# Count matrix of a graph kernel: a visit's pair of edge tiles may begin at any tile of 128 edges

## What was changed

A strip's bounds are counted in tiles of 128 edges (392 of them) and no longer in groups of 256 (196). A visit still takes two tiles, but its first tile may be any. The bounds come from the minimum and maximum of each tile, four per row of the edge list in place of two, so the table's arithmetic runs on 98 x 4 columns in place of 98 x 2, and a second matrix product spreads the maxima. `lows`, `places` and `dsts` become single arrays of one column per tile. The last row of the edge list is loaded in one piece, and the edge features are laid out with 176 rows of zeros behind the 50,000, so that the last pair of tiles can be loaded whole. The diff, cut:

```diff
-TAIL = E - (NG - 1) * GE
-SHIFT = GE - TAIL
+TAIL = E - (NQ - 1) * 512
...
-                sp.dma_start(ids[full:NQ, n, 0:GE], ap[full * 512:full * 512 + GE].rearrange("(q e) -> q e", q=1)).then_inc(loaded, 16)
-                sp.dma_start(ids[full:NQ, n, GE + SHIFT:512], ap[E - TAIL:E].rearrange("(q e) -> q e", q=1)).then_inc(loaded, 16)
+                sp.dma_start(ids[full:NQ, n, 0:TAIL], ap[full * 512:E].rearrange("(q e) -> q e", q=1)).then_inc(loaded, 16)
...
-            w = partf[:, 1, :].rearrange("q (g e) -> q g e", g=2)
-            nc.vector.tensor_reduce(gm[:, 0:2], w, AX.X, ALU.min)
-            step(nc.vector.tensor_reduce(gm[:, 2:4], w, AX.X, ALU.max))
-            for n in range(4):
+            w = partf[:, 1, :].rearrange("q (t e) -> q t e", t=4)
+            nc.vector.tensor_reduce(gm[:, 0:4], w, AX.X, ALU.min)
+            step(nc.vector.tensor_reduce(gm[:, 4:8], w, AX.X, ALU.max))
+            for n in range(8):
                 ins = nc.vector.tensor_scalar(spread[:, n, :], d["ident"][0:NQ, 0:NQ], gm[:, n:n + 1], None, ALU.mult)
...
-            step(nc.vector.tensor_scalar(tab[:, 6:7], tab[:, 4:5], -1.0, float(NG), ALU.mult, ALU.add))
-            step(nc.vector.tensor_scalar(tab[:, 0:1], tab[:, 6:7], float(NG - 2), None, ALU.min))
-            step(nc.vector.tensor_scalar(tab[:, 6:7], tab[:, 0:1], 2.0, None, ALU.add))
+            step(nc.vector.tensor_scalar(tab[:, 6:7], tab[:, 4:5], -1.0, float(NT), ALU.mult, ALU.add))
+            step(nc.vector.tensor_scalar(tab[:, 0:1], tab[:, 6:7], float(NT - 2 * GT), None, ALU.min))
+            step(nc.vector.tensor_scalar(tab[:, 6:7], tab[:, 0:1], float(2 * GT), None, ALU.add))
             step(nc.vector.tensor_tensor(tab[:, 1:2], tab[:, 6:7], tab[:, 5:6], ALU.max))
...
-            nc.tensor.matmul(row_ps[:], ones[:], spread[:], start=True, stop=True).then_inc(row, 1)
+            nc.tensor.matmul(row_ps[:], ones[:], spread[:, 0:4, :], start=True, stop=True)
+            nc.tensor.matmul(most_ps, ones[:], spread[:, 4:8, :], start=True, stop=True).then_inc(row, 1)
...
-            lo.set(entry & 255)
-            end.set(entry >> 8)
+            lo.set(entry & 511)
+            end.set(entry >> 9)
...
-                with sp.Fori(lo, end) as g:
-
-                    start.least(g * GE, E - GE)
+                with sp.Fori(lo, end, GT) as tile:
+
+                    start = bounded(nc, sp.snap(tile * P), NT * P - GE)
...
-                with dve.Fori(lo, end) as g:
-                    at, now = bass.ds(g, 1), n.value
+                with dve.Fori(lo, end, GT) as tile:
+                    t = bounded(nc, tile, NT - GT)
+                    now = n.value
                     for j in range(GT):
+                        at = bass.ds(t + j, 1)
                         dve.wait_ge(counted[j], now)
-                        nc.vector.tensor_scalar(hot_lo[:, j, :], low[:], lows[j][:, at], None, ALU.is_equal)
+                        nc.vector.tensor_scalar(hot_lo[:, j, :], low[:], lows[:, at], None, ALU.is_equal)
                         nc.vector.tensor_scalar(hot_hd[:, j, :], codes[:], shifts[:, bass.ds(w, 1)],
-                                                places[j][:, at], ALU.add, ALU.is_equal).then_inc(hots[j], 1)
+                                                places[:, at], ALU.add, ALU.is_equal).then_inc(hots[j], 1)
...
-                with pe.Fori(pe.snap(lo + 1), end):
+                with pe.Fori(pe.snap(lo + GT), end, GT):
                     visit(u, False)
...
-                    more.greatest((entry >> 8) - (entry & 255), 1)
+                    more.greatest(bounded(nc, (entry >> 9) - (entry & 511) + 1, NT) >> 1, 1)
...
+        if name == "edge_attr_128":
+            a = _np.concatenate([a, _np.zeros((NT * P - E, D), a.dtype)])
```

More of the change, by code:

```diff
@@ L82, in phase_index @@
         local = m.sb("local", [NQ, 512], I32)
[L83 to L86, removed]
+        gm = m.sb("gm", [NQ, 8])
+        spread = m.sb("spread", [NQ, 8, NQ])
+        first = m.sb("first", [NQ, NQ, 4])
+        last = m.sb("last", [NQ, NQ, 4])
         wcol = m.sb("wcol", [NQ, 1])
         ones = m.sb("ones", [NQ, NQ])
-        a = m.sb("a", [NQ, NQ, 2])
-        b = m.sb("b", [NQ, NQ, 2])
-        c = m.sb("c", [NQ, NQ, 2])
+        a = ids[:, 0, 0:4 * NQ].bitcast(F32).rearrange("q (w j) -> q w j", j=4)
+        b = ids[:, 1, 0:4 * NQ].bitcast(F32).rearrange("q (w j) -> q w j", j=4)
+        c = part[:, 0, 0:4 * NQ].bitcast(F32).rearrange("q (w j) -> q w j", j=4)
         tab = m.sb("tab", [NQ, 8])
@@ L95, in phase_index @@
         tab_ps = m.ps("tab_ps", [1, NQ])
+        most_ps = cols_ps[0:NQ, 1, 0:4 * NQ]
         padded, loaded, consts, v, floats, bounds, tp, row, done, turned = (m.sem(n) for n in (
@@ L143, in _ @@
             nc.gpsimd.memset(xall[:, KB - 1, :], 0.0).then_inc(x_zero, 1)
-            nc.gpsimd.iota(first[:], [[-2, NQ], [-1, 2]], base=NG, channel_multiplier=0,
+            nc.gpsimd.iota(first[:], [[-4, NQ], [-1, 4]], base=NT, channel_multiplier=0,
                            allow_small_or_imprecise_dtypes=True).then_inc(consts, 1)
-            nc.gpsimd.iota(last[:], [[2, NQ], [1, 2]], base=1, channel_multiplier=0,
+            nc.gpsimd.iota(last[:], [[4, NQ], [1, 4]], base=1, channel_multiplier=0,
                            allow_small_or_imprecise_dtypes=True).then_inc(consts, 1)
@@ L190, in step @@
                 dve.wait_ge(v, steps[0])
-            dve.wait_ge(loaded, 128)
+            dve.wait_ge(loaded, 96)
             nc.vector.tensor_scalar(part[:, 1, :], ids[:, 1, :], 5, None, ALU.logical_shift_right)
@@ L211, in _ @@
             dve.wait_ge(tp, 1)
-            for n, to in ((0, None), (2, d["lows"]), (3, d["places"])):
+            for n, to in ((0, d["dsts"]), (2, d["lows"]), (3, d["places"])):
                 for j in range(4):
[L215 to L219, removed]
+                    nc.vector.tensor_copy(to[:].rearrange("p (q j) -> p q j", j=4)[:, :, j], cols_ps[:, n, j * NQ:(j + 1) * NQ])
@@ L220, in _ @@
             dve.wait_ge(row, 1)
             dve.wait_ge(consts, 4)
[L222 to L227, removed]
@@ L228, in _ @@
-            step(nc.vector.tensor_tensor(b[:], c[:], last[:], ALU.mult))
-            nc.vector.tensor_reduce(tab[:, 4:5], a[:], AX.XY, ALU.max)
-            step(nc.vector.tensor_reduce(tab[:, 5:6], b[:], AX.XY, ALU.max))
-            step(nc.vector.tensor_scalar(tab[:, 6:7], tab[:, 4:5], -1.0, float(NG), ALU.mult, ALU.add))
-            step(nc.vector.tensor_scalar(tab[:, 0:1], tab[:, 6:7], float(NG - 2), None, ALU.min))
-            step(nc.vector.tensor_scalar(tab[:, 6:7], tab[:, 0:1], 2.0, None, ALU.add))
+            least = row_ps[:].rearrange("w j q -> w q j")
@@ new lines, in _ @@
+            most = most_ps.rearrange("w (j q) -> w q j", j=4)
+            nc.vector.tensor_scalar(a, least, wcol[:, 0:1], None, ALU.is_le)
+            step(nc.vector.tensor_scalar(b, most, wcol[:, 0:1], None, ALU.is_ge))
+            step(nc.vector.tensor_tensor(c, a, b, ALU.mult))
+            nc.vector.tensor_tensor(a, c, first[:], ALU.mult)
+            step(nc.vector.tensor_tensor(b, c, last[:], ALU.mult))
+            nc.vector.tensor_reduce(tab[:, 4:5], a, AX.XY, ALU.max)
+            step(nc.vector.tensor_reduce(tab[:, 5:6], b, AX.XY, ALU.max))
@@ L235, in _ @@
+            step(nc.vector.tensor_scalar(tab[:, 6:7], tab[:, 4:5], -1.0, float(NT), ALU.mult, ALU.add))
+            step(nc.vector.tensor_scalar(tab[:, 0:1], tab[:, 6:7], float(NT - 2 * GT), None, ALU.min))
+            step(nc.vector.tensor_scalar(tab[:, 6:7], tab[:, 0:1], float(2 * GT), None, ALU.add))
             step(nc.vector.tensor_tensor(tab[:, 1:2], tab[:, 6:7], tab[:, 5:6], ALU.max))
-            step(nc.vector.scalar_tensor_tensor(out=tab[:, 3:4], in0=tab[:, 1:2], scalar=256.0, in1=tab[:, 0:1],
+            step(nc.vector.scalar_tensor_tensor(out=tab[:, 3:4], in0=tab[:, 1:2], scalar=512.0, in1=tab[:, 0:1],
@@ L306, in windows @@
     nc = m.nc
-    lo, end = Held(m, eng, "lo", NG - 1), Held(m, eng, "end", NG)
+    lo, end = Held(m, eng, "lo", NT - 2 * GT), Held(m, eng, "end", NT)
     with eng.Fori(0, NWIN, 2) as w0:
@@ L318, in window_entries @@
     _, entries = nc.values_load_multi_w_load_instructions(
-        wins[0:1, bass.ds(first, count)], engines=[eng.engine], min_val=0, max_val=256 * NG + NG,
+        wins[0:1, bass.ds(first, count)], engines=[eng.engine], min_val=0, max_val=512 * NT + NT,
         skip_runtime_bounds_check_because="phase_index clamps the table to the groups there are")
@@ L367, in _ @@
         def _(sp):
-            n, start, due = Held(m, sp, "n", MOST, 1), Held(m, sp, "start", E - GE), Held(m, sp, "due", 8 * MOST, 8)
+            n, due = Held(m, sp, "n", MOST, 1), Held(m, sp, "due", 8 * MOST, 8)
             sp.sem_inc(arrived[1], 8)
@@ L379, in body @@
                     to = ring[:, bass.ds(slot, 1), :, 0:D].rearrange("p a j f -> p (a j) f")
```

(30 more changed lines are left out.)

## The program it belongs to

```python
src = jax.random.randint(k2, (50000,), 0, 3125, jnp.int32)
dst = (3125 * jax.random.uniform(k3, (50000,)) ** 2.0).astype(jnp.int32)
_o = jnp.argsort(dst, stable=True)
src, dst = src[_o], dst[_o]
edge_attr_128 = ...                                   # (50000, 128) float32
...
s   = jax.ops.segment_sum(x[src], dst, num_segments=3125)      # count matrix times x
deg = jax.ops.segment_sum(jnp.ones((50000, 1)), dst, num_segments=3125)
...
# third layer: the sum of edge features by destination
msg_in = jnp.concatenate([h[dst], h[src], edge_attr_128], axis=1)
a = jax.ops.segment_sum(msg_in @ Wm.T + bm, dst, num_segments=3125) / denom
```

## Where the time went without the edit

| what | value |
|---|---|
| median of three runs | 2595.97 us (2594.7 to 2600.52) |
| the profiled execution's own time | 2596.88 us |
| its span in the trace | 2595.0 us |
| TensorE busy over the span | 2022.8 us, 78% |
| VectorE busy over the span | 1715.5 us, 66% |
| first one-hot of the build | at 42.00 us |
| last work of the build's windows on VectorE (`most`) | at 576.19 us |
| TensorE granted clock, 70 to 560 us | 1.00 of full speed |
| mean share of DMA engines, 70 to 560 us | 0.27 |

### One profiled run, no edit

How to read it: one execution, slowest core, us unless ns; L and a number is a source line. 1 busy time by engine, 2 the same in 40 slices (tenths; PEclk the granted TensorE clock), 3 DMA queues, 4 the chain that set the end, 5 groups by cost and what they waited for, 6 DMA issues and landing times. The chain is left out here.

```text
span 2595.0 us, 38504 instructions
## 1 busy us (share of the span) xinstructions
PE 2022.8 (78%) x7982; PEld 816.1 (31%) x8092; DVE 1715.5 (66%) x3530; ACT 771.2 (30%) x1532; POOL 796.0 (31%) x854
## 2 busy tenths in 40 slices
PE   4877777766979967787876867777772888998998
PEld 2333333323436621121211211111110444544454
DVE  5877777767875559998898988889892342432112
ACT  1011222221100135555555545555451111211000
POOL 3000000000000007777777777777775000000000
PEclk8999999997998965555556556565555999999998
DMA  2222222212122210101101011111111432230200
GB/s 87 81 77 76 76 74 76 73 53 77 58 82 61 65 19 15 18 17 20 20 17 20 16 20 19 18 20 17 20 18 27 128 105 79 67 90 26 64 26 25
DMA packets 204272, 126.39 MB, mean 49 GB/s; under 512 B 34044, under 2 KB 203646, under 8 KB 204236
## 3 DMA queue, kind: packets, MB, share of 16 engines
q1 hardware_dynamic: 170758, 109.55, 14.7%
q0 software_dynamic: 25600, 13.16, 3.4%
q10 hardware_dynamic: 7878, 3.22, 0.5%
HBM read 95.69 MB, written 30.14 MB: 48 GB/s over the span
## 5 line engine op out<-in xcount | busy, mean ns | idle before, releaser
L1366 POOL DMA_INDIRECT g_parts<-heads,at_rowno x800 | 765.2, 957 | 284.0 <-issue 255.0
L1413 PE MATMUL at_s_ps<-at_none,at_identb 128*128 128x448 bf16 x700 | 371.1, 530 | 243.8 <-ACT g_parts L1452 139.9
L809 PE MATMUL g_agg<-g_AT,g_parts 128*128 (+1 forms) x2625 | 525.7, 361 | 40.5 <-PEq L874 31.4
L1414 PE MATMUL at_s_ps<-at_ajp,at_pick 12*128 12x448 bf16 x700 | 369.0, 527 | 0.0
L809 PEld LDWEIGHTS g_agg<-g_AT,g_parts 128*128 128x128 bf16 x2625 | 259.6, 100 | 298.0 <-issue 37.1
L413 DVE TENSOR_SCALAR bd_hot_hd<-bd_codes,bd_shifts,gi_places 128x800 bf16<-128x800 int16 x586 | 282.9, 483 | 0.0
L441 PE MATMUL bd_cnt_ps<-bd_hot_hd,bd_hot_lo 128*128 128x512 bf16 x477 | 182.4, 389 | 100.8 <-DVE bd_hot_hd L413 72.4
L412 DVE TENSOR_SCALAR bd_hot_lo<-bd_low,gi_lows 128x128 bf16<-128x128 int16 x586 | 147.4, 252 | 149.3 <-issue 110.9
L1452 ACT COPY at_S<-at_s_ps 128x448 f32<-128x448 f32 x350 | 181.6, 532 | 159.7 <-PE at_s_ps L1414 110.2
L1413 PEld LDWEIGHTS at_s_ps<-at_none,at_identb 128*128 128x128 bf16 x700 | 73.4, 105 | 490.8 <-ACT g_parts L1452 239.9
L1452 ACT COPY g_parts<-at_s_ps 128x448 f32<-128x448 f32 x350 | 181.0, 531 | 129.0 <-PE at_s_ps L1414 122.0
(11 more groups left out here) (346 smaller groups left out, 2026.7 us busy)
## 6 DMA issues: line engine op xcount, KB each, us to landing
bd_ring<-in_edge_attr SPq DMA_DIRECT2D x293, 128.0 KB, 2.1
g_parts<-heads,at_rowno POOLq DMA_INDIRECT x800, 2.4
g_parts<-ptab SPq DMA_DIRECT2D x12, 672.0 KB, 5.8
ptab<-g_stage SPq DMA_DIRECT2D x14, 336.0 KB, 2.9
c_inv<-inv SPq DMA_DIRECT2D x14, 224.0 KB, 3.1
c_xT<-xT SPq DMA_DIRECT2D x14, 224.0 KB, 2.7
g_meT<-meT SPq DMA_DIRECT2D x14, 224.0 KB, 2.5
g_ind<-ind SPq DMA_DIRECT2D x14, 224.0 KB, 4.6
```

What stands on the lines that cost most here:

```text
L809: ins = nc.tensor.matmul(out, d["parts"][:, k, part, :], d["AT"][:, k, bass.ds(c * CH, CH)], start=(k == 0 and part == 0), stop=(k == KB - ...
L1366: nc.gpsimd.indirect_dma_start(G[:, k, :], None, heads, bass.IndirectOffsetOnAxis(ap=rowno[:, k:k + 1], axis=0)).then_inc(q[f"gath{half}"] ...
L1413: nc.tensor.matmul(s_ps[n % SIDES][:, 0:CH], identb[:], none[:, cols], start=True, stop=False)
L1414: nc.tensor.matmul(s_ps[n % SIDES][:, 0:CH], pick[:, h, :], ajp[:, cols], start=False, stop=True).then_inc(q["smm"], 1)
```

## Forecast, written ahead of the run

The prediction took the build to be bound by VectorE and its loop overhead, with loads hidden: 22 visits fewer save 35 us, less 3 us given back, so 32 off 2596 gives 2564 us, between 2551 and 2580.

## Timing with the edit

Run time went down by 1.2%.

The changed kernel takes 2565.88 us (median of four runs, 2561.7 to 2568.8) against 2596.02 us before: the ratio is 0.9878, with a 95% interval of 0.9862 to 0.9895. That is 30.1 us less. The profiled execution of the changed kernel took 2565.41 us, with a span of 2563.6 us against 2595.0 us.

A forecast was written before the change was run, and what follows sets the result against it.

The forecast's parts named there:

- The count: Build loop: 293 visits on the 256-edge grid become 22 fewer with a start on any tile, 18 to 26 by chance.
- The price of a visit: Build loop on VectorE: one visit follows another after 1.62 and 1.61 us, so each saved visit gives 1.6 us.
- The gain of 35 us: Build stage: 22 visits fewer at 1.6 us each take 35 us off the path that sets the end.
- The longer arithmetic of the bounds: Table of bounds: twice the columns, seven operations some 0.2 us longer, four added diagonal products; costs 1 to 2 us, partly hidden.
- The additional register arithmetic in VectorE's loop: Build loop: the second tile's column needs a register addition per use, perhaps 1 us in all if it hides.
- the case for a slower kernel: Build loop: unhidden register arithmetic costs 0.2 us in each of 271 visits, 54 us against 35; 2617 us; chance of slower 0.05.
- Sum: 35 less 3: Whole kernel: 35 us gained in the build less 3 us given back, so 32 us off 2596.
- The terms beside the count: Bounds table and build loop: longer bounds arithmetic, 1 to 2 us, and register additions, perhaps 1 us; 3 us given back.

## Afterwards

### Why the prediction was near: the count of visits carried it, and the terms beside it were mis-sized

The main cause is the number of visits. The change cuts them from 293 to 271, and each costs 1.61 to 1.63 us on the chain that ends the build. With the changed kernel's strips rounded back to groups of 256 edges, and nothing else undone, there were 293 visits again, the build took 531.9 us in place of 495.9 us, and the kernel 2598.94 us in place of 2565.88 us, as slow as before (a ratio of 1.0009, interval 1.0000 to 1.0019). With the strip's start rounded to 512 edges there were 344 visits, the build took 613.6 us and the kernel 2680.0 us.

Point by point:

- The count, worked out from the distribution of destinations: a strip that begins on a grid of 256 edges needs n/256+1 visits for n edges, one that begins on any tile fewer, 22 in all. The trace has 22 fewer. Rounding to 512 was worked out in the same way as 342 and came to 344.
- The price of a visit, read as the step from one visit to the next on VectorE, 1.6 us: right. It is 1.63 and 1.61 us by the two kernels that changed only the count. The gain of 35 us was 35.9 us.
- The longer arithmetic of the bounds, put at 1 to 2 us and partly hidden: the size of VectorE's operations was foreseen (0.36 us became 0.57 us), but not that two of the last steps would fall under GpSimd's work and take 1.80 and 2.04 us where they took 0.16 us. The table was ready 4.7 us later. All of that hid, since the build waits for the splitting of x on GpSimd. What came through took another way, which the prediction did not price: TensorE spreads the bounds ahead of the transposes of x, and the second product (1.30 us) and its wait for eight diagonal products in place of four (0.77 us) put 2.0 us into that chain. In the first trace that chain itself set out 0.9 us earlier, so the build began 1.0 us later, at 42.99 in place of 42.00 us; in a second trace it began at 43.27 us. The size of this term was right, its path was not.
- The additional register arithmetic in VectorE's loop, put at 1 us, and at 54 us in the case for a slower kernel, did not show as a cost at all. At an equal count of 293 the new loops are shorter by 2.3 to 3.8 us (531.86 us against 534.19 and 535.65 us in two traces of the kernel before), with less waiting of VectorE for issue:

```profile
DVE bd_hot_lo L412 <- issue: 110.9, 157, 12.7
```

```profile
DVE bd_hot_lo L410 <- issue: 88.4, 74, 9.0
```

  The first is the kernel before, the second the changed kernel with the old count (us in total, times, longest); the longest is the wait for the build's start. Part of this passes to waits for TensorE, and which part of the change does it was not tried.
- What failed is the step "Sum: 35 less 3". It left out anything behind the build, as if the rest moved up whole. In the traces that rest takes 2021.1 to 2024.6 us with the new loops, at whatever count, against 2018.8 and 2020.4 us in the old. The sum that was measured reads, for the first trace of each kernel: 35.9 us by the count and 2.3 us by the loops, 1.0 us back at the start and 5.8 us back behind the build, 31.4 us of span; by the medians 30.1 us against the 32 us foreseen. The terms beside the count came to a loss of 4.5 us where 3 us were foreseen. That these lie so near is luck: the loops' gain and the loss behind the build, neither of them foreseen, partly cancel.

That all of the change but the count is worth nothing or a small loss is shown by the 2598.94 us against 2596.11 us with the old count; some 2 us of that difference are the experiment's own, as the two operations that it rewrote held GpSimd 5.4 us longer and the build began 2.1 us later. That a loss lies behind the build is read from six traces. The attention takes 1056.0 to 1057.1 us in the four of the new code and 1052.5 and 1053.9 us in the two of the old: 2 to 5 us that stand clear of the spread. The remainder does not. Why the attention is longer with the new code, and its granted clock lower (0.54 to 0.55 against 0.57 to 0.58 in its middle), is not settled.

### What to carry to other kernels

Where a loop takes fixed steps through sorted segments, work out how many steps the grid itself adds: n/step+1 on the step's own grid, and about a quarter of a step less per segment when a strip may begin at half steps (here 22 steps over 98 segments). Take the price of a step from the distance between two starts on the engine that sets the pace, inside a segment; it held here at 22 fewer and at 73 more. To tell the count from the recoding that brings it, put the old bounds into the new code: two edited lines were enough. Look at what the edit itself costs, here some 2 us. And when arithmetic is added in a setup stage, follow which engine's later work stands behind it: here the table's own delay of 4.7 us was hidden, and a matrix product of 1.3 us was not.

### What the runs showed of the hardware

- Two operations of VectorE on 98 x 1 elements took 1.80 and 2.04 us in the changed kernel, against 0.16 us each before, and each ended within 0.03 us of an operation of GpSimd that reads two tensors (29.04 to 31.16 and 31.12 to 33.24 us). The single-input operation just ahead, at 29.20 us and under the same operation of GpSimd, took 0.15 us. The Trainium skill, "SBUF — State Buffer", section "Who interferes with whom", says that a VectorE instruction with two SBUF inputs contends with a GpSimd instruction that reads SBUF, and that the order of issue decides which of the two blocks; the trace agrees, as GpSimd's operations started first, 0.35 and 0.09 us ahead, and kept their 2.12 us. A shift of some 2 us in the index stage was enough to move such steps under GpSimd's work.
- Reading two strip bounds into registers costs VectorE a load of 529 ns by the median of 49, but the gap in its work at every second window is about 1.5 us (median of 48: 1.47 us), which the trace puts down to issue:

```profile
L314 DVEq TENSOR_LOAD <-gi_wins x49: 524/529/784, 41.2 to 529.1; - x49
```

  This is the changed kernel's line for that load (minimum, median and maximum in ns, first and last start). The change left these gaps as they were: the 48 add up to 72.1 us, where they were 71.3 us before. That is twice the 35.9 us that the count brought; how much of it could be had was not tried.
